# A fused attention and mixture-of-experts layer: two ScalarE copies moved by a few instructions, edge work dealt tile by tile, and a bias addition given to VectorE in some tiles

## The diff under test

ScalarE's copies of the transposed norms stand behind the copy of the transposed probabilities of heads 2 and 6 of a tile, where they stood between the exponential of heads 3 and 7 and the copy that follows it. The edge work is listed by tile instead of by group of eight tiles: 40 tiles of segments, 8 of rows, 52 of cells (48 before), 24 of buckets and 4 of slots (8 before), so a cells tile has 12 scatters instead of 13. In the tiles that scatter, VectorE adds the output bias, right ahead of the residual addition, instead of GpSimd.

```diff
--- before.py
+++ after.py
@@ -72,7 +72,7 @@
 
 
 
-EDGE_WORK = ("segments",) * 5 + ("rows",) + ("cells",) * 6 + ("buckets",) * 3 + ("slots",)
+EDGE_WORK = ("segments",) * 40 + ("rows",) * 8 + ("cells",) * 52 + ("buckets",) * 24 + ("slots",) * 4
 SEGMENTS = ((0, 4), (4, 7), (7, 10), (10, 13), (13, 16))
 WORD = 8
 
@@ -141,8 +141,9 @@
         s_dup = [sem(f"s_dup{n}") for n in range(2)]
         s_xnTo = [sem(f"s_xnTo{n}") for n in range(2)]
         s_tabo = [sem(f"s_tabo{n}") for n in range(2)]
-        s_xn, s_preT, s_xnT, s_v, s_vt, s_kq, s_kqc, s_xbo = (
-            sem("s_" + n) for n in ("xn", "preT", "xnT", "v", "vt", "kq", "kqc", "xbo"))
+        s_xn, s_preT, s_xnT, s_v, s_vt, s_kq, s_kqc = (
+            sem("s_" + n) for n in ("xn", "preT", "xnT", "v", "vt", "kq", "kqc"))
+        s_xbo = [sem("s_xbo0")]
         s_mask = [sem("s_mask0"), sem("s_mask1")]
         s_sc, s_mx, s_exp, s_pt, s_pc, s_pv, s_oc = (sem("s_" + n) for n in ("sc", "mx", "exp", "pt", "pc", "pv", "oc"))
         s_rec, s_bc, s_o, s_wo, s_x1, s_xn2, s_postT, s_xn2T, s_h, s_tab, s_tabs = (
@@ -180,7 +181,14 @@
 
         def masked_by_pool(j):
 
-            return j >= 2 and EDGE_WORK[(j - 2) // TN] != "cells"
+            return j >= 2 and EDGE_WORK[j - 2] != "cells"
+
+        def scattering(T):
+            return EDGE_WORK[T] == "cells"
+
+        def added_by_dve(j):
+
+            return j >= LN_LEAD and scattering(j - LN_LEAD)
 
         def masked(j):
 
@@ -257,7 +265,7 @@
             load_segment(0)
             load_segment(1)
             for T in range(TILES + 7):
-                at = T - EDGE_WORK.index("buckets") * TN
+                at = T - EDGE_WORK.index("buckets")
                 if at == 0:
                     load_cells(0)
                 if at > 0 and at % 6 == 3 and at // 6 + 1 < NBSEG:
@@ -309,7 +317,7 @@
 
             def add_bo(j):
                 pool.wait_ge(s_xn, j + 1)
-                pool.tensor_tensor(xb[:, j % (2 * TN), :], xb[:, j % (2 * TN), :], bo[:, :], ALU.add).then_inc(s_xbo, 1)
+                pool.tensor_tensor(xb[:, j % (2 * TN), :], xb[:, j % (2 * TN), :], bo[:, :], ALU.add).then_inc(s_xbo[0], 1)
 
             def make_mask(j):
                 pool.wait_ge(s_adj[j % 2], times(j, 2))
@@ -356,14 +364,14 @@
                 add_bo(j)
             invert_deviation(0, LN_LEAD)
             GROUPS = ROW_CAP // WORD
-            first = EDGE_WORK.index("cells") * TN
-            slots_of = EDGE_WORK.count("cells") * TN
+            first = EDGE_WORK.index("cells")
+            slots_of = EDGE_WORK.count("cells")
             for T in range(TILES):
                 if T >= 2:
                     invert_deviation(1, T - 2)
                 if T + LN_LEAD + 1 < TILES:
                     invert_deviation(0, T + LN_LEAD + 1)
-                if T + LN_LEAD < TILES:
+                if T + LN_LEAD < TILES and not scattering(T):
                     add_bo(T + LN_LEAD)
                 if T + 2 < TILES and masked_by_pool(T + 2):
                     make_mask(T + 2)
@@ -456,16 +464,16 @@
                         exponential(u)
                     if k == 2 and 1 <= T <= TILES:
                         take_output(2 * T - 1)
-                    if k == 3 and T + LEAD < TILES:
-                        take_xnT(T + LEAD)
                     if k == 4 and T + KQ_LEAD < TILES:
                         take_projection(T + KQ_LEAD)
                     if k == 6 and T < TILES:
                         take_output(2 * T)
-                    if k == 7 and 0 <= T - 3 < TILES:
-                        take_xn2T(T - 3)
                     if 1 <= u <= UNITS:
                         take_transposed(u - 1)
+                    if k == 2 and T + LEAD < TILES:
+                        take_xnT(T + LEAD)
+                    if k == 6 and 0 <= T - 3 < TILES:
+                        take_xn2T(T - 3)
 
         @block.vector
         def _(dve):
@@ -529,8 +537,11 @@
 
             def add_residual(R):
                 dve.wait_ge(s_wo, R + 1)
-                dve.wait_ge(s_xbo, R + 1)
+                if not added_by_dve(R):
+                    dve.wait_ge(s_xbo[0], sum(not added_by_dve(n) for n in range(R + 1)))
                 at = xb[:, R % (2 * TN), :]
+                if added_by_dve(R):
+                    link(dve.tensor_tensor(at, at, bo[:, :], ALU.add))
                 dve.tensor_tensor(at, ps[:, B7, 0:D], at, ALU.add).then_inc(s_x1, 1)
 
             def second_measure(R):
@@ -671,30 +682,31 @@
             BUCKET_LAG = 2 * H
             SHARES = (1, 1, 0, 2, 1, 0, 1, 2)
 
-            def edges_within(b, u):
-
-                work = EDGE_WORK[b]
-                u, end = u // H * H + sum(SHARES[:u % H]), u // H * H + sum(SHARES[:u % H + 1])
+            def edges_within(T, k):
+
+                work = EDGE_WORK[T]
+                first, tiles = EDGE_WORK.index(work), EDGE_WORK.count(work)
+                u = (T - first) * H + sum(SHARES[:k])
+                end, all_units = u + SHARES[k], tiles * H
                 if work == "segments":
-                    first, last = SEGMENTS[b]
-                    each = 7 + SEG_CAP // 4
-                    for m in range((last - first) * each * u // 64, (last - first) * each * end // 64):
-                        segment_step(first + m // each, m % each)
+                    each, b = 7 + SEG_CAP // 4, T // TN
+                    start, last = SEGMENTS[b]
+                    for m in range((last - start) * each * (u - 64 * b) // 64, (last - start) * each * (end - 64 * b) // 64):
+                        segment_step(start + m // each, m % each)
                 elif work == "rows":
                     each = 2 * len(ROWS) + 17
-                    for m in range(each * u // 64, each * end // 64):
+                    for m in range(each * u // all_units, each * end // all_units):
                         if m < 2 * len(ROWS):
                             merge(ROWS, m)
                         else:
                             place_keys(m - 2 * len(ROWS))
                 elif work == "buckets":
-                    each, turns = 2 + BSEG_CAP // 4, 64 * EDGE_WORK.count("buckets") - BUCKET_LAG
-                    at = (b - EDGE_WORK.index("buckets")) * 64 - BUCKET_LAG
-                    for m in range(NBSEG * each * max(at + u, 0) // turns, NBSEG * each * max(at + end, 0) // turns):
+                    each, turns = 2 + BSEG_CAP // 4, all_units - BUCKET_LAG
+                    for m in range(NBSEG * each * max(u - BUCKET_LAG, 0) // turns, NBSEG * each * max(end - BUCKET_LAG, 0) // turns):
                         bucket_step(m // each, m % each)
                 elif work == "slots":
                     each = 2 * len(MERGES)
-                    for m in range(each * u // 64, each * end // 64):
+                    for m in range(each * u // all_units, each * end // all_units):
                         merge(MERGES, m, bitonic=8)
 
             for j in range(TN):
@@ -758,7 +770,7 @@
                         if k == at % H and 0 <= R < TILES and R % TN == TN - 1:
                             coefficients(R // TN, step)
                     if u < UNITS:
-                        edges_within(u // 64, u % 64)
+                        edges_within(T, k)
             note_left(0, spare[:, SLOTS:N])
             note_left(1, spare[:, SLOTS:N])
             dve.tensor_scalar(over[:, :], left[:, 0:1], 0.0, None, ALU.is_gt).then_inc(s_over, 1)
```

## The computation

```python
# x: (16, 1024, 256), adj: (16, 1024, 1024) int, 8 heads of 32
def gnn(x, adj):                       # x is layer-normed
    Q, K, V = proj(Wq, bq), proj(Wk, bk), proj(Wv, bv)
    scores = einsum('bhnd,bhmd->bhnm', Q, K) * HD ** -0.5
    attn = softmax(where(adj == 0, -inf, scores))
    return einsum('bno,po->bnp', heads(attn @ V), Wo) + bo

def ffn(x, edge_index):                # x is layer-normed
    h = x_flat @ W_gat                 # (16384, 16)
    e = leaky_relu(a_src[src] + a_dst[dst], 0.2)
    alpha = softmax of e over the edges of each dst
    agg = segment_sum(h[src] * alpha, dst) + b_gat
    w = softmax of the top 2 of 4 expert scores of layernorm(agg)
    return sum over experts: w * (gelu(x @ W1 + b1) @ W2 + b2)

x = x + gnn(layernorm(x), adj)
x = x + ffn(layernorm(x), edge_index)
```

## The kernel as it stood

| | us |
|---|---|
| median of three runs | 4748.04 |
| lowest and highest | 4744.94, 4748.22 |
| the profiled execution | 4746.96 |
| its span | 4745.2 |
| attention phase, first to last exponential | 39.3 to 2666.4 |

### One profiled run, no edit

The page is one execution under the profiler, slowest core; times in us unless marked ns, Lnnn a source line. Parts: engine busy times, 40 slices in busy tenths (PEclk is TensorE's granted clock), DMA queues, the critical chain, the costliest instruction groups (busy, mean ns, idle before and its releaser), DMA issues. The chain is left out here.

```text
span 4745.2 us, 121528 instructions
## 1 busy us (share of the span) xinstructions
PE 4396.8 (93%) x49804; PEld 2957.1 (62%) x49804; DVE 3623.4 (76%) x6869; ACT 2756.8 (58%) x4289; POOL 2270.9 (48%) x2541
## 2 busy tenths in 40 slices
PE   7999999999998889889998799999999998989999
PEld 4666666666665556556666466666666666656666
DVE  7999899986666666679998787787778747846655
ACT  6999999889998888889989511111111113122221
POOL 2232333247777777743222277777777751200000
PEclk9999999999999999999999899999999999999999
DMA  3222221112211212121111421222222231033553
GB/s 102 66 63 66 63 64 55 55 56 57 57 52 52 54 49 56 46 63 53 56 53 50 89 59 53 58 57 62 53 58 61 44 46 36 33 116 117 203 208 141
DMA packets 220232, 330.24 MB, mean 70 GB/s; under 512 B 84256, under 2 KB 149024, under 8 KB 216480
## 3 DMA queue, kind: packets, MB, share of 16 engines
q1 hardware_dynamic: 168000, 295.04, 19.2%
q0 software_dynamic: 49152, 26.63, 3.9%
q10 hardware_dynamic: 2528, 0.79, 0.1%
HBM read 201.80 MB, written 103.74 MB: 64 GB/s over the span
## 5 line engine op out<-in xcount | busy, mean ns | idle before, releaser
L513 DVE CUSTOM_DVE_ANT_0 sc<-ps,mb 128x1024 f32<-128x1024 f32 x1024 | 1231.4, 1223 | 298.0 <-PE ps L803 180.8
L416 ACT ACTIVATE sc<-sc,top 128x1024 f32<-128x1024 f32 x1024 | 1172.9, 1145 | 87.7 <-DVE top L513 86.7
L1012 ACT ACTIVATE x_hid<-x_ps,x_b 128x512 f32<-128x512 f32 x512 | 351.0, 687 | 1478.2 <-PE x_ps L1003 1478.1
L423 ACT ACTIVATE pT<-ps 128x1024 f32<-128x1024 f32 x1024 | 1045.1, 1021 | 195.6 <-PE ps L815 185.1
L1165 POOL DMA_INDIRECT m_G<-tab_scratch,m_arena x768 | 899.5, 1171 | 263.0 <-issue 226.7
L815 PEld LDWEIGHTS ps<-ident,sc 64*128 64x128 f32 x16384 | 596.8, 139 | 578.4 <-issue 574.8
L1003 PE MATMUL x_ps<-x_xT,x_w 128*128 128x512 f32 x2048 | 926.8, 599 | 19.0 <-PEq L1527 10.5
L1021 PE MATMUL x_ps<-x_w,x_hid 128*128 128x256 f32 x4096 | 937.2, 381 | 0.0
L1021 PEld LDWEIGHTS x_ps<-x_w,x_hid 128*128 128x128 f32 x4096 | 765.7, 190 | 151.3 <-issue 59.7
L815 PE MATMUL ps<-ident,sc 64*128 64x64 f32 x16384 | 730.5, 229 | 63.9 <-ACT pT L423 60.4
L335 POOL DMA_INDIRECT cells_scratch<-skey,sidx x624 | 624.8, 1001 | 212.7 <-issue 212.7
(11 more groups left out here) (236 smaller groups left out, 4678.7 us busy)
## 6 DMA issues: line engine op xcount, KB each, us to landing
adjb<-in_adj SPq DMA_DIRECT2D x128, 512.0 KB, 3.9
early_scratch<-x_y SPq DMA_DIRECT2D x92, 512.0 KB
l_early<-early_scratch SPq DMA_DIRECT2D x23, 2048.0 KB, 8.4
xb<-in_x SPq DMA_DIRECT2D x128, 128.0 KB, 4.0
qd<-qf SPq DMA_DIRECT2D x128, 128.0 KB
x_scratch<-xb SPq DMA_DIRECT2D x128, 128.0 KB
xnT_scratch<-xn2T SPq DMA_DIRECT2D x32, 512.0 KB
x_xT<-xnT_scratch SPq DMA_DIRECT2D x32, 512.0 KB, 5.3
```

The costliest lines, as they stand in the source:

```text
L416: act.activation(sc[:, u % SCR, :], sc[:, u % SCR, :], ACT.Exp, bias=top[:, u % 16:u % 16 + 1], scale=-1.0, accum_out=den[:, u % 16:u % 16 ...
L423: act.activation(pT[:, u % PTR, :].rearrange("p (c r n) -> p r c n", c=TN, r=2), ps[:, T0:T0 + 2, :].rearrange("p r (c n) -> p r c n", c=T ...
L513: dve.tensor_tensor_reduce(out=sc[:, u % SCR, :], in0=ps[:, at:at + 2, :].rearrange("p b n -> p (b n)"), in1=mb[:, T % 4, :], scale=1.0, s ...
L1012: act.activation(self.hid[:, n % 2, f, :], self.ps[:, f % 2, :], ACT.Gelu, bias=self.b1[:, n % NE, f:f + 1]).then_inc(self.s_act, 1)
```

## A guess before measuring

GpSimd was taken to bound the scatter tiles, with TensorE's 19.1 us floor beneath, and VectorE to limit gains elsewhere. Savings of 70, 30 and 11 us minus about 8 us gave 103 us: 4645 us, between 4605 and 4700.

## On the chip

Run time went down by 2.2%.

| | before | after |
|---|---|---|
| median, us | 4748.13 | 4645.09 |
| lowest to highest, us | 4744.94 to 4750.86 | 4642.28 to 4646.19 |
| ratio, 95% interval | | 0.9782 [0.9765, 0.9799] |
| span of the profiled execution, us | 4745.2 | 4643.7 |

What follows compares the result with a forecast made beforehand.

Steps and rivals of the forecast that it cites:

- the term for the scatter tiles: Attention phase, 52 scatter tiles: 1.35 us saved in each, 70 us in all.
- The main cause: Scatter tiles: GpSimd, saturated at 20.8 us per tile, stops being the limit; TensorE's two norm-copy waits of 0.5 us vanish.
- The copies as the cause of TensorE's waits: Sorting tiles: xnT and xn2T copies sat behind a 1.3 us exponential; moved ahead, both 0.5 us waits should vanish.
- Tiles 0 to 39: The 40 segment tiles: 0.75 us saved each, 30 us, not the whole 1.05 because VectorE is over 90% busy.
- GpSimd's load: Scatter tiles: one scatter fewer (1.34 us) and no bias addition (0.72 us) take 2.1 us off 20.8, to about 19.
- TensorE's floor of 19.1: Scatter tiles: once GpSimd stops being the limit, the tile time approaches TensorE's 19.1 us.
- The stretches where VectorE sets the pace: 8 row and 24 bucket tiles: 0.35 us saved each, 11 us, since VectorE is 96% busy.
- The crowded last tiles: Slot tiles: 54 merge steps of 0.7 us pressed into four tiles cost about 8 us.
- The way to slower: Earlier copies delay exponentials 0.37 us twice a tile, slot tiles cost 15 us, GpSimd wins nothing: about 4765 us; slower 0.03.

## Looking back

### Why the prediction was right in its sum, and wrong in three of its terms

The forecast was 4645 us, and the kernel took 4645.09 us against 4748.13 before. The agreement to 0.1 us is luck: the term for the scatter tiles was 33 us too small, the others together 34 us too favourable.

**The main cause, right.** In the scatter tiles two limits lay one above the other, GpSimd's scatters and small work, which held the tiles to 20.8 us on average, and TensorE's pace with two waits for ScalarE's norm copies, about 20.2 us. Both show in the kernel before: its first 20 scatter tiles take 20.2 us each, and the other 28, with GpSimd's slack used up, 21.3. The change takes both limits away, and tiles 48 to 95 go from 999.7 to 911.1 us, 88.6 of the 103 us. Either part alone gives less there. With only ScalarE's two norm copies moved, the kernel took 4716.32 us and these tiles 999.2 us: nothing, because GpSimd held them. With the copies put back where they were in the changed kernel, it took 4734.92 us and these tiles 967.6 us: GpSimd's relief is worth 32 us until TensorE's waits hold them. The copies alone save 30 us, the rest alone 11 us, and together they save 103: some 60 us come only when both limits go.

**The copies as the cause of TensorE's waits, right.** The forecast said that the two waits of 0.5 us per tile would vanish, since the copies no longer stand behind a 1.3 us exponential. They did: 10.6 and 11.0 us from 400 to 820 us before, none after. Tiles 0 to 39 save 25.5 us where 30 were forecast. The first eight save nothing and the other 32 0.8 us each; in the first VectorE was busy 135.64 of 140 us before (60 to 200 us, 97%), in the later ones 434.81 of 480 (340 to 820 us, 91%).

**GpSimd's load, right.** The forecast took 2.1 us off GpSimd's 20.8 us per tile (one scatter of 1.34 us with its gap, 0.72 us for the bias). With the edge work alone dealt as before in the changed kernel, 13 scatters a tile, it took 4685.88 us; with the bias addition alone back on GpSimd, 4672.97 us. Both are dear, so both halves of the relief count. By the scatters' first and last starts GpSimd needs 19.1 us per tile after the change, 19.7 with the bias back and 21.1 before, when the tiles ran at 20.8 on average because GpSimd fell behind them. After the change it still falls behind TensorE's 18.97, but the stretch ends before that shows in a tile. The Trainium skill, GPSIMD Engine Reference, section 8 "Key points", says to use GpSimd for indirect DMAs and reductions across partitions. By the same section of the Trainium skill VectorE is about twice as fast at elementwise work. The trace agrees roughly: the same bias addition took 0.72 us on GpSimd and 0.42 us on VectorE, 1.7 times.

**The size of the scatter term, too small.** It was forecast as 1.35 us saved in each of 52 tiles, 70 us. The 48 tiles that scatter in both kernels save 1.85 us each (20.83 to 18.98), and the four that were bucket tiles 14.1 us: 102.7 us. The forecast left a margin of about 0.35 us over TensorE's floor of 19.1, which was not needed: TensorE, relieved of every wait but some 0.4 us per tile, ran at 18.98. And one of tiles 96 to 99, tile 97, took 29.2 us before, because GpSimd had a backlog: tile 96 began at 2019.5 us, the last scatter at 2046.2. SyncE's queue has the load of the sorted cells, which waits for the scatters, ahead of the load of a later input tile; that one was issued at 2055.7 us, and VectorE stood idle for it (waits, 2019 to 2110 us, before):

```profile
DVE stats L475 <- DMA xb<-in_x: 6.9, 1, 6.9
```

After the change the backlog is shorter (tile 100 began at 1976.5 us, the last scatter at 1996.0), and the tile in the same place, 101, takes 21.4 us.

**The stretches where VectorE sets the pace, too favourable.** 11 us were forecast for row and bucket tiles. The rows give 4.3 us; tiles 100 to 119 take 413.1 us where they took 410.2. Two things make this up. The copies gain little there: with them moved and nothing else, tiles 100 to 119 take 408.4 us. And the bias addition, which the forecast priced at nothing on VectorE because VectorE was 66% busy in the scatter tiles, comes 13 tiles later than GpSimd's: 13 of the 52 additions fall behind the scatter tiles, where VectorE sets the pace. Tiles 102 to 115 take 290.5 us with them and 284.9 us with the bias added by GpSimd again, 5.6 us for 11 additions of 0.42 us. As for the copies, their waits are removed from TensorE and return as waits for the maximum; TensorE before, 2070 to 2500 us, and after, 2020 to 2480 us:

```profile
PE ps L803 <- DVE top L513: 11.8, 22, 1.2
PE ps L782 <- ACT xnT L396: 10.9, 20, 0.6
PE ps L849 <- ACT xn2T L438: 10.0, 19, 0.6
```

```profile
PE ps L815 <- DVE top L521: 42.6, 48, 2.3
```

The sum of the three before is 32.7 us, that of after 42.6 us. VectorE was 96% busy in the bucket stretch, and a change that leaves its work as it is shortens such a tile by little, one that adds to it makes it longer.

**The crowded last tiles, mis-sized most for its size.** The forecast charged 8 us for the slot merges in four tiles instead of eight. The last eight tiles take 28.0 us more (174.8 us against 146.8), 6.1 us of it in tiles 120 to 123, which do bucket work now, and 22 us in the four slot tiles. With the old dealing alone put back in the changed kernel the last eight take 146.1 us. The 54 merge steps of 0.7 us are 37.8 us of VectorE's time in either case, 4.7 us per tile in eight tiles and 9.5 in four. The 4.7 us more make a slot tile 5.5 us longer, 23.7 us where tiles 124 to 126 took 18.2. The timeline of a slot tile, in the changed kernel, shows why (idle time before in brackets):

```profile
2502.77 0.70 PE L815 MATMUL ps<-k,qf 32*128 32x512 f32 x2
...
2504.48 2.13 DVE L615 TENSOR_TENSOR kept<-spare 128x512 f32<-128x512 f32 x2
...
2506.65 1.22 DVE L521 CUSTOM_DVE_ANT_0 sc<-ps,mb 128x1024 f32<-128x1024 f32 x1
2507.80 0.69 DVE L615 TENSOR_TENSOR spare<-kept 128x512 f32<-128x512 f32 x1
2508.52 1.22 DVE L521 CUSTOM_DVE_ANT_0 sc<-ps,mb 128x1024 f32<-128x1024 f32 x1
2509.81 1.22 PE L815 MATMUL ps<-k,qf 32*128 32x512 f32 x2 [2.92 <-DVE top L521]
2510.82 1.06 PE L815 MATMUL ps<-k,qf 32*128 32x512 f32 x2
2511.83 1.12 PE L827 MATMUL ps<-ident,sc 64*128 64x64 f32 x16
2512.87 2.68 PE L840 MATMUL ps<-pT,vt 128*32 128x128 f32 x64
2515.48 0.71 PE L827 MATMUL ps<-ident,sc 64*128 64x64 f32 x16
```

Merges (L615) stand ahead of and between the two maxima (L521) of a pair of heads, so TensorE waits 2.92 us for them, to 2509.81 us. Its granted clock falls within this wait, 0.7 us from its start, to the lower of its two levels, 1.2 GHz (the records give 2507.6 to 2514.4 us): the scores take 1.22 and 1.06 us instead of 0.70 and 0.59. From these scores to the next transposes 5.67 us pass, where 3.60 us pass from 2498.53 to 2502.13 us in the same tile for the same work at 2.4 GHz. These rows of the two stretches give length, TensorE's busy time and records, and then the granted clock:

```profile
2495.00:2502.00 7.00, 4.74 (x107) 1.00 0.18 35
2509.00:2516.00 7.00, 6.19 (x104) 0.61 0.01 4
```

That is 2.1 us of TensorE's time per fall of 6.8 us. The records show four of these, one in each slot tile, and two of 3.4 us in the bucket tiles just before. With eight slot tiles the last eight tiles have one fall of 3.4 us in the kernel before, one with the copies alone moved, and none with the old dealing put back in the changed kernel. By the Trainium skill, TensorE: Matmul & The Clock Gate, "HAM oscillation", waits for data that come back in each round let the clock fall each time, so that each round starts cold; the slot tiles agree in that each has a fall, though they wait for VectorE. How the 28.0 us divide between crowding and clock was not measured alone. From the 2.1 us and the lengths of the six falls, an estimate is at most 8 to 11 us for the clock; VectorE sets the pace there, so not all that TensorE loses need lengthen the tiles.

**The way to slower, which did not come.** The forecast feared that an earlier copy would hold up the exponentials behind it, for 4765 us in all. That figure was not worked out: the 15 us it names for the slot tiles make 4763, and what the delays would add or the lost waits take off is left open. With the copies moved and nothing else no stretch became more than 1.4 us longer, and TensorE's waits for probability copies, 8.8 us from 400 to 820 us before, are 3.4 us in the changed kernel.

### What to carry to other kernels

Where two limits lie within a few per cent of each other, change both before judging either: here one is worth 30 us, the other 11 us, both together 103 us. Price a change stretch by stretch, by the engine that ends the wait in that stretch; a wait taken from TensorE where VectorE is 96% busy comes back under another name. Ask in which tiles moved work will really stand, and not only how full its new engine is in the tiles that it leaves: here a quarter of the bias additions landed where VectorE had no room, for about 6 us. Work pressed into an engine that is nearly full can cost more than its own length, as the engine that waits for it may also lose its clock: 5.5 us for 4.7 us of merges, the clock included.

### What the runs showed of the hardware

In the slot tiles the granted clock fell to its lower level during a wait of 2.9 us, and the next group of matmuls paid for it, 0.70 us becoming 1.22. The fall began 0.7 us after TensorE's last matmul, so the length of this one wait is not its whole cause: from 2495 to 2502 us TensorE had been busy for 4.74 of 7 us at the full clock, with shorter waits of 0.2 and 0.5 us after that. What exactly makes the clock fall these runs do not separate.

The same shows where GpSimd holds the scatter tiles. With the copies moved alone, TensorE waited up to 4.1 us at a time for the maximum, and the records of the granted clock hold 68.3 us at half speed in the 999.2 us of tiles 48 to 95; before the change it was 10.2 us and after it none. TensorE's busy time from 1060 to 1960 us rose from 810.2 to 823.9 us for slightly fewer matmuls (13330 records for 13438). The stretch was no longer for it, 999.2 us for 999.7, as GpSimd set the pace of those tiles.
